# Folding key, query and output biases into row 255 of the weights of a tokenizer, attention and mixture-of-experts kernel

## The diff under test

The keys', queries' and output weights get their last row subtracted from every row, and row 255 then takes the bias. Element 255 of a normalised row is set to 1 once and is no longer written. The bias matmuls of keys and output, the bias of the squared queries, column 257 of the sum of keys and rows, and the pass of `make_m` that added the value bias are gone. The setup subtracts the last rows and loads one more array.

```diff
@@ tensor engine
-            bv_b = scr[:, 5652:5652 + 2 * P].rearrange("p (c m) -> p c m", c=DC)
...
+            pe.wait_ge(coef_made, KC // 2 + 1)
             for d in range(DC):
                 for c in range(DC):
                     mm = pe.matmul(half(4, d), w_vT_f[:, c, d * P:d * P + P], w_out_f[:, c, :], start=c == 0, stop=c == 1)
-            mm.then_inc(w_made, 1)
-            pe.wait_ge(coef_made, KC // 2 + 1)
-            for c in range(DC):
-                mm = pe.matmul(half(5, 0), bv_b[:, c, :], w_out_f[:, c, :], start=c == 0, stop=c == 1)
             mm.then_inc(w_made, 1)
@@ keys
-                    three(pe, o, turned(0, d, t), turned(1, d, t), w_k[:, 0, d, :], w_k[:, 1, d, :], d == 0, False)
-                pe.matmul(o, first2[:, :], row_k[:, :], start=False, stop=True).then_inc(k_made, 1)
+                    mm = three(pe, o, turned(0, d, t), turned(1, d, t), w_k[:, 0, d, :], w_k[:, 1, d, :], d == 0, d == 1)
+                mm.then_inc(k_made, 1)
@@ add_kx
-                    mm = three(pe, bank[2 + c][:, 0:D + 1], hi, lo, xn_hi[:, t % 4, 0:D + 1], xn_lo[:, t % 4, 0:D + 1],
+                    mm = three(pe, bank[2 + c][:, 0:D], hi, lo, xn_hi[:, t % 4, :], xn_lo[:, t % 4, :],
@@ product_1
-                    three(pe, o, turned(0, d, u), turned(1, d, u), w_vo[:, 0, d, :], w_vo[:, 1, d, :], d == 0, False)
-                pe.matmul(o, first2[:, :], row_o[:, :], start=False, stop=True).then_inc(p1_made, 1)
+                    mm = three(pe, o, turned(0, d, u), turned(1, d, u), w_vo[:, 0, d, :], w_vo[:, 1, d, :], d == 0, d == 1)
+                mm.then_inc(p1_made, 1)
@@ scalar engine
-            act.wait_ge(w_made, KC // 2 + 2)
-            act.activation(w_vo32[:], bank[4][:, :].rearrange("p (c n) -> p c n", c=DC), ACT.Copy)
-            act.activation(bvo[:], half(5, 0), ACT.Copy).then_inc(w_kept, 1)
+            act.wait_ge(w_made, KC // 2 + 1)
+            act.activation(w_vo32[:], bank[4][:, :].rearrange("p (c n) -> p c n", c=DC), ACT.Copy).then_inc(w_kept, 1)
...
-                act.activation(xn32[:, t % 2, :], h_a[:, t % HA, :], ACT.Identity, scale=rstd[:, t % 4:t % 4 + 1],
+                act.activation(xn32[:, t % 2, 0:D - 1], h_a[:, t % HA, 0:D - 1], ACT.Identity, scale=rstd[:, t % 4:t % 4 + 1],
...
-                    ins = act.activation(q2[:, G % 2, f, :], bank[4 + f][:, :], ACT.Square, scale=1.0 / WS,
-                                         bias=col_q[:, f:f + 1])
+                    ins = act.activation(q2[:, G % 2, f, :], bank[4 + f][:, :], ACT.Square, scale=1.0 / WS)
...
                 if G % CHUNKS == 1:
-                    act.wait_ge(m_ready, G // CHUNKS + 1)
+                    act.wait_ge(m_summed, G // CHUNKS + 1)
@@ vector engine, setup
+            dve.memset(xn32[:, :, D - 1:D], 1.0)
...
+                dve.tensor_scalar(w_vT[:, c, 0:D - 1], w_vT[:, c, 0:D - 1], w_vT[:, c, D - 1:D], None, ALU.subtract)
+            dve.drain()
+            dve.tensor_copy(w_vT[:, :, D - 1:D], bv_col.unsqueeze(2)).then_inc(coef_made, 1)
...
+            for c in range(DC):
+                dve.tensor_tensor(w_qkv[:, c, 0:2 * D], w_qkv[:, c, 0:2 * D], w_qk_last, ALU.subtract)
+            dve.drain()
+            dve.scalar_tensor_tensor(out=w_qkv[:, DC - 1, 0:2 * D], in0=b_qk, scalar=pick[:, 2:3],
+                                     in1=w_qkv[:, DC - 1, 0:2 * D], op0=ALU.mult, op1=ALU.add)
...
-            rows(row_k[:, :], b_qkv[:, D:2 * D], hi16, lo16)
...
-            dve.tensor_tensor(tmp, bvo[:, :], b_out, ALU.add)
             dve.drain()
-            dve.tensor_scalar(tmp, tmp, WS, None, ALU.mult)
-            dve.drain()
+            dve.tensor_tensor(scr[:, 3328:3584], scr[:, 3328:3584], b_out, ALU.add)
             split(w_vo[:, 0], w_vo[:, 1], scr[:, 3072:3584].rearrange("p (c n) -> p c n", c=DC))
-            rows(row_o[:, :], tmp, hi16, lo16)
@@ make_m
+                dve.drain()
                 for c in range(DC):
-                    dve.scalar_tensor_tensor(out=m32[:, c, :], in0=bvo[:, :], scalar=kxs[:, c, D:D + 1], in1=half(0, c),
-                                             op0=ALU.mult, op1=ALU.add)
+                    dve.tensor_scalar(m_at[:, b % 2, 0, c, :], half(0, c), minv[:, 1, c:c + 1], None, ALU.mult)
                 dve.drain()
                 for c in range(DC):
-                    dve.tensor_scalar(m_at[:, b % 2, 0, c, :], m32[:, c, :], minv[:, 1, c:c + 1], None, ALU.mult)
-                dve.drain()
-                for c in range(DC):
-                    ins = dve.scalar_tensor_tensor(out=m_at[:, b % 2, 1, c, :], in0=m32[:, c, :], scalar=minv[:, 1, c:c + 1],
+                    ins = dve.scalar_tensor_tensor(out=m_at[:, b % 2, 1, c, :], in0=half(0, c), scalar=minv[:, 1, c:c + 1],
```

More of the change, by code:

```diff
@@ L53 @@
 YR = 6
-SETUP_LOADS = 16
+SETUP_LOADS = 17
 UC = 3
@@ L76, in build @@
         w_r = sb("w_r", [P, 2, DC, E], F16)
-        bvo = sb("bvo", [P, D], F32)
-        row_k = sb("row_k", [P, D], F16)
-        row_o = sb("row_o", [P, D], F16)
         row_2 = sb("row_2", [P, E, D], F16)
-        col_q = sb("col_q", [P, DC], F32)
         col_1 = sb("col_1", [P, E, DC], F32)
@@ L90, in build @@
         ones16 = sb("ones16", [P, P], F16)
-        pick = sb("pick", [P, 2], F32)
+        pick = sb("pick", [P, 3], F32)
         eps_ln = sb("eps_ln", [P, 1], F32)
@@ L117, in build @@
         r_q = sb("r_q", [P, 4], F32)
-        w_means = sb("w_means", [P, 6], F32)
+        w_means = sb("w_means", [P, 4], F32)
         top = sb("top", [P, 4, 8], F32)
@@ L141, in build @@
         with ExitStack() as setup_only:
-            scr = sb("scr", [P, 5908], F32, setup_only)
+            scr = sb("scr", [P, 5906], F32, setup_only)
         h_b = sb("h_b", [P, RING, D], F32)
@@ L154, in build @@
         xn2T = sb("xn2T", [P, TR, 2 * D], F16)
-        kxs = sb("kxs", [P, DC, D + 1], F32)
+        kxs = sb("kxs", [P, DC, D], F32)
         k4acc = sb("k4acc", [P, 2, D], F32)
@@ L158, in build @@
         kxT = q4[:, 0, :]
-        m32 = q4[:, 1, :].rearrange("p (c d) -> p c d", c=DC)
         with ExitStack() as a_only:
@@ L167, in build @@
             xn32 = sb("xn32", [P, 2, D], F32, a_only)
-            xn_hi = sb("xn_hi", [P, 4, D + 2], F16, a_only)
-            xn_lo = sb("xn_lo", [P, 4, D + 2], F16, a_only)
+            xn_hi = sb("xn_hi", [P, 4, D], F16, a_only)
+            xn_lo = sb("xn_lo", [P, 4, D], F16, a_only)
             k2 = sb("k2", [P, 2, D], F32, a_only)
@@ L342, in _ @@
             load(scr[:, 4608:4624].rearrange("p (c n) -> p c n", c=DC), a["w_r"])
-            load(scr[:, 4624:5392], a["b_qkv"])
-            load(scr[:, 5392:5648], a["b_out"])
-            load(scr[:, 5648:5652], a["b_qv_col"])
+            load(scr[:, 4624:5136], a["b_qk"])
+            load(scr[:, 5136:5648], a["w_qk_last"])
+            load(scr[:, 5648:5904], a["b_out"])
+            load(scr[:, 5904:5906], a["b_v_col"])
             load(col_1[:].rearrange("p e c -> p (e c)"), a["b_1"])
@@ L773, in normalise @@
                 settled(act)
-                act.activation(xn32[:, t % 2, :], h_a[:, t % HA, :], ACT.Identity, scale=rstd[:, t % 4:t % 4 + 1],
+                act.activation(xn32[:, t % 2, 0:D - 1], h_a[:, t % HA, 0:D - 1], ACT.Identity, scale=rstd[:, t % 4:t % 4 + 1],
                                bias=norm_by[:, 1, t % 4:t % 4 + 1]).then_inc(xn_made, 1)
                 act.wait_ge(xn_made, t + 1)
-                act.activation(xn_hi[:, t % 4, 0:D], xn32[:, t % 2, :], ACT.Copy).then_inc(xn_hi_made, 1)
+                act.activation(xn_hi[:, t % 4, :], xn32[:, t % 2, :], ACT.Copy).then_inc(xn_hi_made, 1)
             def keys_high(t):
@@ L990, in _ @@
             dve.memset(ones16[:, :], 1.0)
-            dve.memset(xn_hi[:, :, D:D + 1], 1.0)
-            dve.memset(xn_lo[:, :, D:D + 1], 0.0)
+            dve.memset(xn32[:, :, D - 1:D], 1.0)
             dve.memset(before[:, :], 0.0)
@@ L1008, in _ @@
             dve.tensor_copy(ids_f[:, :], ids_0[:, :])
-            bv_col = scr[:, 5648:5652]
+            bv_col = scr[:, 5904:5906]
+            w_vT = scr[:, 4096:4608].rearrange("p (c n) -> p c n", c=DC)
             for c in range(DC):
-                ins = dve.tensor_copy(scr[:, 5652 + c * P:5652 + c * P + P], bv_col[:, 2 + c:3 + c].to_broadcast([P, P]))
-            ins.then_inc(coef_made, 1)
+                dve.tensor_scalar(w_vT[:, c, 0:D - 1], w_vT[:, c, 0:D - 1], w_vT[:, c, D - 1:D], None, ALU.subtract)
+            dve.drain()
+            dve.tensor_copy(w_vT[:, :, D - 1:D], bv_col.unsqueeze(2)).then_inc(coef_made, 1)
             dve.tensor_scalar(first2[:, :], ones16[:, :], pick[:, 0:1], None, ALU.mult)
@@ L1018, in _ @@
             w_r32 = scr[:, 4608:4624].rearrange("p (c n) -> p c n", c=DC)
-            b_qkv = scr[:, 4624:5392]
-            b_out = scr[:, 5392:5648]
+            b_qk = scr[:, 4624:5136]
+            w_qk_last = scr[:, 5136:5648]
+            b_out = scr[:, 5648:5904]
             means = w_means
```

(26 more changed lines are left out.)

## The program it belongs to

```python
h = tok(x)                      # rfft of 16-sample patches, stride 8, then @ W.T: 4 x 4096 rows of 256
h = h + attn(layernorm(h))
h = h + moe(layernorm(h))       # 8 experts, the best 2 of them, gelu

def attn(x, W_qkv, b_qkv, W_out, b_out):
    q, k, v = jnp.split(x @ W_qkv + b_qkv, 3, axis=2)
    q = q - jnp.mean(q, axis=2, keepdims=True)
    k = k - jnp.mean(k, axis=2, keepdims=True)
    q2, k2 = q * q, k * k
    k2 = l2_normalize(k2 / (sum(k2) + EPS_DIV), axis=-2)
    q2 = l2_normalize(q2 / (sum(q2) + EPS_DIV), axis=-1)
    kv = jnp.einsum('bnc,bnd->bcd', k2, v)
    t2 = jnp.einsum('bnc,bcd->bnd', q2, kv) / math.sqrt(N)
    return (v + t2) @ W_out + b_out
```

## Baseline

| | before |
|---|---|
| median (lowest to highest) of 3 runs, us | 1752.17 (1749.12 to 1756.66) |
| the profiled execution: its own time, us | 1754.43 |
| its span, us | 1752.2 |
| mean granted TensorE clock | 0.948 |
| busy: TensorE, VectorE, ScalarE, GpSimd | 87%, 65%, 61%, 47% |

### One profiled run, no edit

The page is one execution under the profiler, slowest core; times in us unless marked ns, Lnnn a source line. Parts: engine busy times, 40 slices in busy tenths (PEclk is TensorE's granted clock), DMA queues, the critical chain, the costliest instruction groups (busy, mean ns, idle before and its releaser), DMA issues. The chain is left out here.

```text
span 1752.2 us, 45299 instructions
## 1 busy us (share of the span) xinstructions
PE 1531.1 (87%) x13769; PEld 1348.7 (77%) x13769; DVE 1144.8 (65%) x3867; ACT 1070.9 (61%) x2756; POOL 818.8 (47%) x672
## 2 busy tenths in 40 slices
PE   7899999999999999899998677717999988998894
PEld 6899878898888989789896555516887777777783
DVE  6455547788768787877877876745665555555552
ACT  1577758787867878778887566623454444444442
POOL 0011111143333333333334333454788887888887
PEclk9999989999999999999999778858999999999997
DMA  3333322344334444434422543357888888888886
GB/s 102 109 91 92 90 66 86 96 132 128 120 109 126 128 130 123 126 111 127 131 88 92 164 142 108 109 165 151 132 145 140 143 137 133 137 144 136 144 137 92
DMA packets 175271, 212.99 MB, mean 122 GB/s; under 512 B 21440, under 2 KB 148544, under 8 KB 174912
## 3 DMA queue, kind: packets, MB, share of 16 engines
q1 hardware_dynamic: 121856, 139.03, 27.5%
q0 software_dynamic: 53184, 71.08, 24.2%
HBM read 100.68 MB, written 109.35 MB: 120 GB/s over the span
## 5 line engine op out<-in xcount | busy, mean ns | idle before, releaser
L1477 POOL DMA_INDIRECT out<-y_all,row_at x284 | 455.2, 1603 | 118.7 <-issue 59.4
L1458 POOL DMA_INDIRECT xs_rows<-xrow,slot_u x256 | 263.4, 1029 | 293.7 <-DVE slot_u L1247 212.9
L278 PE MATMUL bank<-w_tok,x_hi 128*128 128x256 f32 x1024 | 306.6, 299 | 42.8 <-DVE m_at L1177 11.1
L1452 POOL TENSOR_TENSOR k4acc<-k4acc,k 128x256 f32<-128x256 f32 x124 | 97.9, 790 | 435.3 <-ACT k L789 434.6
L279 PE MATMUL bank<-w_tok,x_lo 128*128 128x256 f32 x1024 | 293.5, 287 | 0.0
L280 PE MATMUL bank<-w_tok,x_hi 128*128 128x256 f32 x1024 | 293.0, 286 | 0.0
L895 ACT ACTIVATE g_all<-bank,col 128x256 f32<-128x256 f32 x284 | 119.1, 470 | 219.6 <-PE bank L280 219.5
L278 PEld LDWEIGHTS bank<-w_tok,x_hi 128*128 128x128 f32 x1024 | 200.1, 195 | 50.0 <-issue 34.2
L279 PEld LDWEIGHTS bank<-w_tok,x_lo 128*128 128x128 f32 x1024 | 200.5, 196 | 0.6
L280 PEld LDWEIGHTS bank<-w_tok,x_hi 128*128 128x128 f32 x1024 | 200.1, 195 | 0.0
L278 PE MATMUL bank<-xT_all,w 128*128 128x256 f16 x568 | 158.0, 278 | 22.0 <-issue 20.6
(11 more groups left out here) (226 smaller groups left out, 4667.3 us busy)
## 6 DMA issues: line engine op xcount, KB each, us to landing
x_raw<-x_in SPq DMA_DIRECT2D x128, 288.0 KB, 2.9
xg_all<-xs_rows SPq DMA_DIRECT2D x142, 258.0 KB, 3.5
h_rows<-h_a SPq DMA_DIRECT2D x128, 128.0 KB, 1.7
h_b<-h_rows SPq DMA_DIRECT2D x128, 128.0 KB, 2.8
out<-h_b SPq DMA_DIRECT2D x128, 128.0 KB, 2.7
xs_rows<-xnT SPq DMA_DIRECT2D x18, 258.0 KB, 3.9
out<-y_all,row_at POOLq DMA_INDIRECT x284
xs_rows<-xrow,slot_u POOLq DMA_INDIRECT x256, 2.9
```

Of the source, the lines that this page charges most:

```text
L278: eng.matmul(o, hi, w_hi, start=first, stop=False, skip_group_check=free)
L1452: pool.tensor_tensor(k4acc[:, p, :], k4acc[:, p, :], k4[:, t % 2, :], ALU.add).then_inc(k4_added, 1)
L1458: pool.indirect_dma_start(xs_rows[x], bass.IndirectOffsetOnAxis(slot_u[:, t // 4 % 2, t % 4, x:x + 1], 0), xrow[:, t % RING, :].bitcast(F3 ...
L1477: pool.indirect_dma_start(out, bass.IndirectOffsetOnAxis(row_at[:, r, hh:hh + 1], 0), y[r][:, hh * D:hh * D + D], None, compute_op=ALU.add)\
```

## Measured

Faster: a run takes 1.4% less time than it did.

| | before | after |
|---|---|---|
| median of 4 runs, same chip, us | 1753.72 (1749.12 to 1756.66) | 1729.72 (1727.59 to 1733.72) |
| ratio, 95% interval | | 0.9863 [0.9846, 0.9879] |
| profiled execution: time, span, us | 1754.43, 1752.2 | 1729.29, 1727.0 |
| mean granted TensorE clock | 0.948 | 0.946 |
| TensorE matmuls | 13769 | 13509 |

The account below looks back on a forecast made before the run. TensorE, busy 530.26 of 550 us, was taken to bound the kernel where the change acts. Bias matmuls 22, setup 3 and combined matrix 2 sum to 27 us, giving 1726 us, between 1716 and 1741; faster by over 0.5% had chance 0.89.

Parts of the forecast that it names:

- column 257: Sum of keys and rows: dropping the 257th column, like the one more load, is worth nothing that can be seen.
- nine tenths of 220 matmul places, 22 us: Embedding, TensorE-bound: 220 of 256 bias matmuls at 0.11 us each make 24 us, of which nine tenths, 22 us, is taken.
- 36 matmuls that bring little: Tail after embedding: about 36 output-bias matmuls fall where TensorE is busy only 40.55 of 60 us, so they bring little.
- The setup was to end 3 us sooner: Setup: splitting and masking the output bias row, additions, four small matmuls and one copy go; it ends about 3 us sooner.
- The experts' stage: Last stage, from about 1140 us on: it keeps its length.
- the combined matrix was to bring 2 us: Combined matrix: one VectorE pass less a batch, on a wait costing TensorE 11.1 us in all, brings about 2 us.
- The strongest way to the other side: Token stage: denser matmuls lower the 0.99 granted clock; 0.03 of 835 us loses 25 us, leaving about 1750 us.

## Looking back

### Why the time was near the forecast and its parts were not

The forecast was 1726 us, between 1716 and 1741; 1729.7 us was measured. The sum of 27 us was near the measured 24, but that is in part luck: the bias matmuls were put at 22 us and gave 13, and what other parts gave on ScalarE and VectorE, with no term or too small a one, made up for about half of that.

**The main cause.** About half of the gain is the 256 bias matmuls of keys and output; the other half is shorter work of ScalarE and VectorE on the chain that TensorE waits for, and a shorter setup. Taking the bias matmuls out alone gave 13.0 us (ratio 0.9935); with them put back into the changed kernel, 11.1 us of gain stayed (ratio 0.9929). Of those, the squaring of the queries without a bias column gave 3.4 us alone, the shorter making of the combined matrix 3.8 us alone, and the setup ends 2.1 us sooner by the two traces. 13.0 + 3.4 + 3.8 + 2.1 = 22.3 us, against 24.0 (by the ratios instead of the medians 11.4 + 3.7 + 5.4 + 2.1 = 22.6). The rest is within the intervals; column 257 and the other small parts had no run of their own. The parts add: the bias matmuls are worth 0.65% in the kernel before and 0.66% in the kernel after, and in the repeating group of four steps they took 0.3 us and the query bias 0.2 us, together the 0.5 us by which the change shortened it from 30.0 to 29.5 us.

**The step that failed: nine tenths of 220 matmul places, 22 us.** The prediction read from 530 busy us of 550 that TensorE sets the pace of embedding, and priced each bias matmul at its place in the queue, 0.11 us. That price held only in the first 40 steps, where the attention products don't run yet: seven steps shortened by 0.8 us. In the steady part embedding repeats in groups of four steps. There 0.88 us of bias matmuls went from each group, and with only them gone its period fell from 30.0 to 29.7 us. Half of the missing 0.6 us can be seen where TensorE comes early and waits for VectorE, in one step of the four: the first weight load of the keys follows 0.07 us behind VectorE's split of the turned tile in both kernels, but with the bias matmuls out it stands 0.51 us behind the start of the transposes instead of 0.20. The place of the other half was not found. That wait is a sign and not the cause: with one VectorE operation moved out of its way in the kernel before, the waits of this kind fell from 5.2 to 0.5 us in all and the period stayed at 30.0 us. Once a group, with the bias matmuls and without, TensorE also waits 0.5 us for VectorE's split of the input. Matmuls overlap, each recorded for 0.27 us and followed after 0.11 us, so such a gap hides in the busy time: 96% busy was no proof that the engine was the limit. The Trainium skill says so too: "Perfetto Trace Analysis", section "Identifying the Most-Contended Engine", calls the matmul busy share no good measure of how near TensorE is to its roof, and names the share of weight loads instead. By that share the stretch had 479.76 of 550 us, 87%, still above ScalarE's 79%, so here the period showed it.

**The step that missed a part: the bias of the squared queries.** The prediction gave it no term. The kernel before with the squaring's bias column left out shows ScalarE's part in the pace: 692 ns became 602 ns, twice in a group, and the group's period fell by 0.2 us with all matmuls in place. The Trainium skill, "ScalarE: Activation LUTs", section "What ACT_TABLE_LOAD costs", puts each per-partition pointer operand of an ACTIVATE at about 93 ns; this trace agrees, with 90 ns.

**The step on the tail: 36 matmuls that bring little.** The prediction gave next to nothing to the matmuls behind the end of embedding, as TensorE is busy for only 40.55 of 60 us there. In the kernel before, taken out of the last 40 tiles alone, the output bias gave 4.1 us (interval 1.6 to 5.6), 0.04 to 0.14 us each where the place in the queue is 0.11. In the kernel after, this stretch is 260.0 us long without them and 260.8 with both bias matmuls put back, so there they did bring little. Why the two differ was not taken apart: each is read from single traces, and the granted clock of the stretch was 0.77 before, 0.73 after and 0.76 with the matmuls put back.

**Steps that held.** The setup was to end 3 us sooner: it was 2.1 by the two traces, and 2.8 by the mean of seven traces with the old setup and three with the new. The experts' stage kept its 568.0 us, though it starts at 1184.2 us and not at about 1140. **A term that was too small:** the combined matrix was to bring 2 us by a wait of 11.1 us; the wait fell to 8.9, but alone the edit gave 3.8 us (interval 2.3 to 8.4).

**The strongest way to the other side**, a lower granted clock, did not come in embedding, where the prediction put it: the clock was 0.99 in both kernels. Behind embedding it did fall, from 0.77 to 0.73. And in embedding it was a real danger. When one VectorE operation was moved to the next step in the changed kernel, the granted clock of embedding was 0.96, embedding took 873.3 us instead of 851.5, and the kernel 1741.0 us. The low stretches come right behind a wait of 1.0 us, once in four steps, for VectorE's split of the input, which that move had delayed from 0.5 us: 13 of 17 such waits had one. What else decides it is not settled, as 4 had none, nor had waits of 1.1 us early in embedding.

### What to carry to other kernels

Price a saving by the period of the repeating group before and after, not by the busy share of the busiest engine: three engines at 96, 78 and 79% here shared the pace, so in the steady part a matmul was worth a third of its place, and 90 ns off ScalarE the whole 90 ns. Look for a releaser that ends within 0.1 us of its waiter's start: there a saving on the waiting engine can be taken back, though to move that one releaser away brought nothing in the period here. Count what a change removes on every engine, also the operand that only makes an instruction shorter.

### What the hardware showed that was not expected

A bias column costs a ScalarE squaring of 128x512 from PSUM 90 ns, 692 against 602 ns.

The granted clock can fall from 0.99 to 0.96 over a stage by the move of one 0.6 us operation of VectorE, with the same number of matmuls (x7216 and x7218 in the windows), and the stage got 22 us longer. In one such stretch TensorE started 17 matmuls where it otherwise starts 34, and 13 of the stretches began right behind a wait of 1.0 us.
